# Layer statistics also taken inside the retrieval loop, and five small matmuls before the scan left out

**Trace summary.** The page is one execution under the profiler, slowest core; times in us unless marked ns, Lnnn a source line. Parts: engine busy times, 40 slices in busy tenths (PEclk is TensorE's granted clock), DMA queues, the critical chain, the costliest instruction groups (busy, mean ns, idle before and its releaser), DMA issues.

```text
span 818.0 us, 8456 instructions; the slowest of 8 cores (797.3 to 818.0 us)
## 1 busy us (share of the span) xinstructions
PE 671.9 (82%) x3035; PEld 297.7 (36%) x3035; DVE 248.8 (30%) x595; ACT 209.7 (26%) x309; POOL 29.1 (4%) x58
## 2 busy tenths in 40 slices
PE   0095998997303899799999999599999999999993
PEld 0042322443102444244444444344444444444441
DVE  0266220455564216322222032323222222211223
ACT  2022322334424220322112122513211211113222
POOL 1000000000000000000000000000000000000000
PEclk9997655999855799899999999699999999999998
DMA  9999700000021144244444111014444444400111
GB/s 190 188 273 171 124 0 1 0 1 2 0 28 23 26 78 76 31 78 76 76 78 78 26 52 52 1 51 103 70 75 67 77 78 75 77 0 26 52 53 77
DMA packets 12281, 53.40 MB, mean 65 GB/s; under 512 B 1376, under 2 KB 1376, under 8 KB 11728
## 3 DMA queue, kind: packets, MB, share of 16 engines
q0 software_dynamic: 7632, 36.08, 26.6%
q1 hardware_dynamic: 4608, 16.78, 6.0%
HBM read 80.12 MB, written 8.39 MB: 108 GB/s over the span
## 4 chain that ended last, share of the span: by engine, by line
PE 72%; DVE 9%; issue 7%; DMA 6%; ACT 5%; DVEq 0%; POOL 0%; ACTq 0%; POOLq 0%
PE pg L642 19%; PE pu L650 19%; PE pu L719 10%; PE pf L719 10%; DMA cubb<-cuT 5%; PE pb L364 4%; PE cp L236 4%; ACT t1a L439 2%; DVE sqd L418 2%; PE pt L579 2%; DMA wgu<-wgu 2%; ACT t1a L411 2%; PE pb L359 1%; DVE sta L544 1%; DVE x2t L583 1%
## 5 line engine op out<-in xcount | busy, mean ns | idle before, releaser
L642 PE MATMUL pg<-x2t,wgu 128*128 128x512 bf16 x768 | 177.7, 385 | 11.7 <-DVE xw L669 5.8
L650 PE MATMUL pu<-x2t,wgu 128*128 128x512 bf16 x768 | 173.6, 379 | 0.0
L663 ACT ACTIVATE sil<-pg,z 128x512 bf16<-128x512 f32 x96 | 65.5, 687 | 243.8 <-PE pg L642 243.7
L642 PEld LDWEIGHTS pg<-x2t,wgu 128*128 128x128 bf16 x768 | 75.0, 99 | 108.6 <-issue 25.5
L650 PEld LDWEIGHTS pu<-x2t,wgu 128*128 128x128 bf16 x768 | 75.2, 98 | 90.6
L669 DVE SCALAR_TENSOR_TENSOR xw<-sil,pu 128x512 bf16<-128x512 bf16 x64 | 43.7, 688 | 169.7 <-PE pu L650 167.6
L481 PE MATMUL pr<-hc,zt 128*128 128x512 bf16 x256 | 62.6, 389 | 7.5 <-ACT t1a L411 6.6
L236 PE MATMUL cp<-cubb,cbtb 128*128 128x512 bf16 x128 | 30.4, 403 | 40.9 <-DMA cubb<-cuT 40.9
L719 PE MATMUL pf<-wdtb,xw 128*128 128x512 bf16 x256 | 57.9, 379 | 2.1 <-DVE hc L669 2.1
L719 PE MATMUL pu<-wdtb,xw 128*128 128x512 bf16 x256 | 59.1, 385 | 0.0
L669 DVE SCALAR_TENSOR_TENSOR hc<-sil,pu 128x512 bf16<-128x512 bf16 x32 | 22.0, 688 | 89.5 <-PE pu L650 89.5
(11 more groups left out here) (95 smaller groups left out, 440.4 us busy)
## 6 DMA issues: line engine op xcount, KB each, us to landing
wgu<-wgu POOLq DMA_DIRECT2D x48, 512.0 KB, 5.6
x<-xin SPq DMA_DIRECT2D x16, 512.0 KB, 36.0
out<-x SPq DMA_DIRECT2D x16, 512.0 KB, 2.6
wdtb<-wdt POOLq DMA_DIRECT2D x1, 6144.0 KB, 40.6
cbtb<-cbt POOLq DMA_DIRECT2D x1, 2048.0 KB, 23.0
cubb<-cuT POOLq DMA_DIRECT2D x1, 2048.0 KB, 36.9
cstf_s<-cstf POOLq DMA_DIRECT2D x1, 257.0 KB, 8.5
cstb_s<-cstb POOLq DMA_DIRECT2D x1, 128.0 KB, 8.8
```

The costliest lines, as they stand in the source:

```text
L642: pe_g[eta][c] = op("tensor", lambda e, sl=sl, c=c, d=d: e.matmul(PG[sl][:, 512 * c:512 * c + 512], WGU[sl][:, 128 * d:128 * d + 128], X2T ...
L650: pe_u[eta][c] = op("tensor", lambda e, sl=sl, c=c, d=d: e.matmul(PU[sl][:, 512 * c:512 * c + 512], WGU[sl][:, 1024 + 128 * d:1024 + 128 * ...
L663: sc_sil[eta][c] = op("scalar", lambda e, sl=sl, c=c: e.activation(SIL[sl][:, 512 * c:512 * c + 512], PG[sl][:, 512 * c:512 * c + 512], AF ...
```

**Old kernel.**

| what | value |
|---|---|
| time, median of 3 runs | 818.93 us |
| profiled execution: time / span of its slowest core | 819.56 us / 818.0 us |
| spans of the 8 cores | 797.3 to 818.0 us |
| busy share TensorE / VectorE / ScalarE | 82% / 30% / 26% |
| 175 to 200 us: TensorE / VectorE / ScalarE busy, granted clock | 21.59 / 14.35 / 10.20 us, 1.00 |
| 225 to 250 us: TensorE / VectorE / ScalarE busy, granted clock | 0.70 / 18.04 / 5.31 us, 0.50 |

**Computes.**

```python
def attn(x, bind_key, unbind_key, gate, decay):
    bound = circ_conv(x, bind_key)                    # along the 1024 columns
    d = sigmoid(decay)
    decay_matrix = where(diff >= 0, d ** diff, 0)     # diff = t - s
    hologram = einsum('ts,bsd->btd', decay_matrix, bound)
    return x + gate * circ_corr(hologram, unbind_key)

def ffn(x, w_gate, w_up, w_down):                     # weights / 127, hidden 3072
    h = silu(x @ wg.T) * (x @ wu.T)
    return h @ wd.T

x = x + layernorm(attn(layernorm(x)))
x = x + layernorm(ffn(layernorm(x)))
```

**Change tried.** It leaves out five 64x64 matmuls before the scan. In the retrieval loop it takes the statistics of tiles 0 to 7 as each is finished, and after the loop it calls `ln_combine` for them. `emit_ln2(0, 0)` behind it is as before, and the value `dv_ln2a_early` isn't used elsewhere.

```diff
     w("scalar", "DV", dv_hcg)
-    w("tensor", "SC", dv_ccevac[15])
-    for wv in (stat_fin[9], stat_fin[11], stat_fin[13], stat_fin[15], dv_ln1):
-        w("tensor", "DV", wv)
-        op("tensor", lambda e: e.matmul(
-            CP[0][0:64, 0:64], L0B[:, 0:64], L0B[:, 0:64],
-            start=True, stop=True, skip_group_check=True))
     for I in range(NCH):
...
         if t >= 2:
             attn_stage3(t - 2)
+            tl = t - 2
+            if tl <= 7:
+                p2 = 12 * (tl % 2)
+                w("vector", "DV", dv_xattn[tl])
+                if tl >= 2:
+                    w("vector", "DV", agg_fin[tl - 2])
+                op("vector", lambda e, tl=tl, p2=p2: e.bn_stats(STA[:, p2:p2 + 6], X[tl][:, 0:512]))
+                stat_fin[tl] = op("vector", lambda e, tl=tl, p2=p2:
+                                  e.bn_stats(STA[:, p2 + 6:p2 + 12], X[tl][:, 512:1024]), "DV")
+                if tl >= 1:
+                    q2 = 12 * ((tl - 1) % 2)
+                    w("vector", "DV", stat_fin[tl - 1])
+                    op("vector", lambda e, tl=tl, q2=q2: e.bn_aggr(aggr_out(MV1, tl - 1), STA[:, q2:q2 + 6]))
+                    gap("vector", 64)
+                    agg_fin[tl - 1] = op("vector", lambda e, tl=tl, q2=q2:
+                                         e.bn_aggr(aggr_out(MV2, tl - 1), STA[:, q2 + 6:q2 + 12]), "DV")
         if t >= 1:
             sc_sqa[t - 1] = attn_stage2(t - 1)
         sc_cp[t] = attn_stage1(t)
     sc_sqa[TN - 1] = attn_stage2(TN - 1)
     attn_stage3(TN - 2)
     attn_stage3(TN - 1)
+    w("vector", "DV", stat_fin[7])
+    q2 = 12 * (7 % 2)
+    op("vector", lambda e, q2=q2: e.bn_aggr(aggr_out(MV1, 7), STA[:, q2:q2 + 6]))
+    gap("vector", 64)
+    fin2 = op("vector", lambda e, q2=q2: e.bn_aggr(aggr_out(MV2, 7), STA[:, q2 + 6:q2 + 12]), "DV")
+    w("vector", "DV", fin2)
+    dv_ln2a_early = ln_combine(0, 8, M1c, R2s, NB2s, fold=INV127)
```

**Predicted.** The prediction took a ring of waits between VectorE and ScalarE, not TensorE, as the bound where the change acts. Added terms of 11.2 + 1.4 + 2.7 = 15.3 us led to 834.5 us, range 829 to 841 us.

**Outcome.** The edit cost 2.2% of the run time.

The changed kernel takes 837.98 us (median of 9 runs, 833.93 to 943.25) against 819.42 us (10 runs): 1.0219 of the time before, with a 95% interval of 1.0198 to 1.024, or about 18 us more (16.2 to 19.7). The runs far above the median are disturbed ones, in which the cores of one die are slower at a lower granted clock; the ratio leaves them out. It is slower, and whether by more than 2% is just at the edge of what the interval can tell. The profiled execution took 836.91 us, with a span of 835.3 us on its slowest core, number 7; the slowest core before was number 6.

The account below looks back on a forecast made before the run.

Parts of the forecast that it names:

- The ring as the bound, and its price: Retrieval loop: VectorE and ScalarE wait on each other, 5.64 us a turn; statistics add 1.60 us a tile, first about 1.4.
- The second combination on VectorE's path: After the loop: one more pair of aggregations and the combination stand on VectorE's path and cost 2.66 us.
- Nothing is taken out for this: After the loop: the old pass over tiles 0 to 7 still runs and nothing reads the early result.
- The five small matmuls: Before the scan: they stand in idle TensorE time; leaving them out matters only for granted clock, 0 to 3 us.
- nothing behind the loop would absorb the added time: Behind the loop: weights wait long in their buffers, so nothing can absorb the added 15.3 us.
- within 2%: Whole kernel: 834.5 us, a loss just inside the bound of 835.3 us; chance 0.53.
- the case that the scan pays 3 us more in granted clock: Scan: TensorE, idle longer, gets the lower clock for longer, giving 838 us; slower by over 2% had chance 0.46.

**Why the prediction was right, and where it was off.**

The main cause of the measured outcome: the statistics were put on a ring of waits between VectorE and ScalarE that sets the pace of the retrieval loop, and nothing was taken out for them. The loop grew by 12.8 us on every core. In the changed kernel six of the eight turns that carry statistics took 7.27 to 7.29 us and not 5.64 us. With the same statistics moved into the time in which VectorE waits for ScalarE anyway, the loop's 12.8 us came back in full, and the kernel took 822.27 us, 1.0049 of the time before and not 1.0219.

- The ring as the bound, and its price. The forecast put the statistics' pace of 1.60 us a tile on a turn of 5.64 us, 12.6 us in all for eight tiles. The first turn became 1.4 us longer, the second 1.6 us and the other six 1.64 us each, and the loop 12.8 us. This was right, mechanism and size; the small rest is a short wait of VectorE for its own addition.
- The second combination on VectorE's path. The forecast had 2.7 us; the stretch between the loop and the first transposition grew by 3.1 us. The work itself took 253.78 + 0.17 - 251.21 = 2.74 us, and 0.3 us of the rest is one late start in the old pass behind it: a step of its combination (L277) starts 0.39 to 0.40 us after the one before it on every core, where before it was 0.08 to 0.09 us. The profile shows nothing that it waited for. Right mechanism, 0.4 us short.
- "Nothing is taken out for this". The early result is read by nobody and the old pass runs on. With the old pass left out and the early result used, the kernel took 1.0011 of the time before: 12.8 us paid in the loop, 12.0 us saved behind it. So the change loses because the old pass is kept, and its place in the ring is why it would not have won with the old pass gone. With both mended the kernel took 0.9819 of the time before.
- The five small matmuls. The forecast gave them nothing on the path, and 0 to 3 us by the granted clock. Leaving them out alone measured 1.5 us (0.2 to 2.8 us), but the scan, where the clock could have cost, took 59.74 us against 59.78 us on the slowest core, with a granted clock of 0.61 in both. And with them put back into the changed kernel, the ratio was 1.0225, no better than without. So a small price is possible and a cause in the scan isn't shown.
- The total. Forecast 834.5 us with a range of 829 to 841 us, measured 837.98 us. The terms give 818.93 + 15.3 = 834.2 us; the 0.3 us above that have no source in the forecast. The forecast also said that nothing behind the loop would absorb the added time, because the weights wait long in their buffers: nothing was absorbed, but in the feed-forward part some cores wait up to 2.2 us in all for weights in the kernel before and up to 2.0 us in the changed one, and others not at all, so the stated reason holds only in part. The stage borders that moved in every core give 12.8 + 3.1 + 0.35 = 16.3 us (the 0.35 us are a late start of VectorE near the very end); the ratio says 18 us (16.2 to 19.7). The rest, up to 3.4 us, stays open. In the profiled executions it lies in the feed-forward part: from its first matmul to the end it took 541.7 us before and 543.6 us after, on average over the 8 cores. But single executions of the five other kernels, with the same code there, gave averages of 541.4 to 544.6 us, so this is not shown to be an effect of the change. The forecast favoured "within 2%" by 0.53 to 0.46; the loss landed at 2.2%, with 2% inside the interval. The sum stood 1 us from that bound, so this split was never more than a coin's toss, and on which side of 2% the time fell is luck. What the forecast had too small was the late starts, 0.3 us behind the loop and 0.35 us at the end, and the rest that stays open, not a mechanism. The 838 us that the forecast gave for the case that the scan pays 3 us more in granted clock is nearly the measured time, but by accident: the scan grew by 0.3 us.

The Trainium skill, page "Perfetto Trace Analysis", section "Optimization Strategies", says to keep TensorE busy by improving the engines that block the critical path while it waits. The trace agrees: with the statistics moved into VectorE's wait and the old pass left out, the kernel took 0.9819 of the time before. It also shows more than the rule says: within one engine that blocks the path, VectorE, the same work cost 1.6 us a tile in one place and nothing some instructions earlier.

**What to carry to other kernels.**

Before work is moved "under" a loop that seems to have an idle engine, follow one turn of the loop: an engine that is 57% busy (14.35 of 25 us here) can still set the pace, because its busy pieces are links of a ring, and only its waits are free. Put the extra work right in front of an instruction that waits for another engine and check that it fits the wait (1.5 us into 1.71 us here); behind that instruction it was paid in full here. And when a computation is moved, see that the old one is gone and that somebody reads the new result.

**What the runs showed of the hardware.**

The scan has three lengths. In the profiled execution before, the same program took 45.6 to 45.7 us for it on cores 1 and 2, 51.5 to 51.7 us on cores 0 and 4, and 59.8 to 60.1 us on the other four. These are the stretch views, from 80 to 140 us, of cores 2 and 3 of the kernel before (columns: us, TensorE, its weight loads, VectorE, ScalarE and GpSimd busy, each with the number of instructions, granted clock, DMA share, GB/s):

```profile
80.00:140.00 60.00, 52.79 (x240) 21.90 (x243) 17.24 (x32) 23.88 (x42) 0.00 (x0) 0.90 0.28 47
```

```profile
80.00:140.00 60.00, 53.54 (x177) 18.19 (x176) 12.01 (x17) 18.95 (x32) 0.00 (x0) 0.61 0.32 54
```

The granted clock goes with the length: 0.90 on core 2 in this window, whose last 15 us are already the loop, and 0.61 on core 3, which in the same 60 us does 177 matmuls and not 240. Over each core's own scan it is 0.86 for 45.7 us (core 2), 0.73 for 51.7 us (core 0) and 0.61 for 60.0 us (core 3), with the same 18 instructions of VectorE and 32 of ScalarE in it. The changed kernel has the same three lengths (45.6, 51.7 and 60.1 us) on other cores. Every profiled execution, of all seven kernels, had at least three cores with the long scan, and its slowest core was one of them; so a change is compared on cores with the same length. From the scan's first matmul to the last addition the cores with the long scan took 731.9 us on average before (4 cores) and 750.1 us after (5 cores), 18.2 us more, which is what the ratio says. What decides which length a core gets was not tried. The Trainium skill, page "TensorE: Matmul & The Clock Gate", section "What's actually happening", says that the number of matmuls at the lower clock at a kernel's start varies from run to run, and that this ramp costs less than 1% of a typical kernel. The trace agrees that the clock varies with the same program, here from core to core; but the difference isn't in one ramp at the start: it runs through a whole stage, and is worth 14.4 us, 1.8% of 818 us, which the page's figure doesn't cover.

A lower clock that costs nothing. In the changed loop, with TensorE idle more of each turn, the granted clock fell from 1.00 to 0.86 between 175 and 200 us (stretch view of the changed kernel, core 7):

```profile
175.00:200.00 25.00, 17.29 (x64) 6.68 (x63) 16.78 (x47) 7.28 (x12) 0.00 (x0) 0.86 0.00 0
```

The loop took 98.42 to 98.51 us on all cores all the same: TensorE works up to four tiles ahead of the ring, and its matmuls are not a link of it.

Late starts at fixed places. From the first of the second half's down projections to the end, all cores took 92.41 to 92.43 us before, and 92.77 to 92.79 us in all three kernels that have both passes (645 instructions on VectorE in the changed kernel), while the two that use the early result (595 instructions) are back at 92.42 to 92.44 us. It is one late start of VectorE; in the changed kernel's timeline the last addition but one waits 1.86 us, where before it waited 1.51 us:

```profile
828.04 1.23 DVE L437 TENSOR_TENSOR x<-x,t1f 128x1024 f32<-128x1024 f32 x1 [1.86 <-ACT t1f L433]
```

ScalarE had not started its tile later: the addition starts 1.76 us after ScalarE's instruction for it does, and before it was 1.41 us, so the 0.35 us aren't ScalarE's doing. The eighth of the 16 additions of the feed-forward part does the same (1.86 to 1.88 us and not 1.50 to 1.51 us), while the first one waits less (7.12 to 7.13 us and not 7.47 to 7.48 us). All this holds on all 8 cores of the three kernels with 645 instructions, and on none of the four with 595. So the late starts stand at fixed places that differ between the two programs of VectorE; whether its length is what moves them, and what makes them, was not tried.
